# Edge pass: an item's gathers begin when three of the preceding item's four have landed

## The chip, the cores and the metric

The program runs on one core of a Trainium2 chip. A core has a matrix engine (TensorE, PE in the profile), an elementwise engine (VectorE, DVE), an engine for activation functions (ScalarE, ACT), a general engine (GpSimd, POOL) and an engine that mostly starts transfers (SyncE, SP). Each runs its own list of instructions in order; the lists meet at semaphores. Sixteen DMA engines move data between HBM and the on-chip memory. The metric is device time in microseconds (us) of one execution.

## The reference

The input is a graph of 6250 nodes with 256 features and 200,000 edges, sorted by destination. Three blocks are added to the node features, of which only the first matters here, a graph attention with 8 heads of 32:

```python
h = (x @ W.T).reshape(n, H, D)
h_src, h_dst = h[src], h[dst]
alpha = einsum(h_src, a_src) + einsum(h_dst, a_dst)
enc = relu(edge_attr @ edge_W.T + edge_b)
alpha = alpha + sum(enc * h_dst, axis=-1)
alpha = where(alpha >= 0, alpha, 0.2 * alpha)
ex = exp(alpha - segment_max(alpha, dst)[dst])
attn = ex / maximum(segment_sum(ex, dst)[dst], 1e-10)
out = segment_sum(h_src * attn[..., None], dst)
x = x + out + bias + mix(layernorm(x))   # a linear attention block
x = x + ffn(layernorm(x))                # a routed feed-forward block, 8 experts
```

`h[src]` is a gather: each edge needs the row of its source node.

## The kernel before

The kernel runs in stages, one behind the other. First it normalizes the nodes, computes `h` and writes it to HBM as a table, `h_tab`, of 6250 rows of 272 numbers (8 attention sums, then 8 heads of 32 numbers and a one). Next comes the linear attention block. Then, from about 860 to 3400 us, comes the edge pass, which the change touches. The feed-forward block with its routing ends the program.

In the edge pass the edges stand in slices of 512, and the work is cut into 440 items: an item is one slice together with one tile of 125 destination nodes. Four items make a group, and the softmax runs by groups. The engines work on an item in a pipeline that is written out: at step k, TensorE encodes the edges of item k, sums the attention of item k - 2 and adds up the messages of item k - 12; ScalarE applies the relu of item k, and copies the attention sums of the gathered rows of item k - 1 (`keep_asrc`, line 760); VectorE multiplies for item k - 1 and forms the messages of item k - 11 from the gathered rows (`m_msg`, line 1541). The order on each engine is that of the code.

GpSimd does little in this stage but gather. For an item it starts four indirect transfers (line 515), each of which fetches 128 rows of `h_tab`, 1088 bytes a row, to 128 partitions. There are 16 slots of four such tiles, 7 in the buffer `gbuf` and 9 in `al`. A slot is free again when the messages of the item 16 back are used up (`m_used`). The indices come from SyncE in groups of four items (`load_idx`, line 412, two buffers `idx`), which also loads what the softmax needs at the seams (`load_links`, lines 420 and 423).

The landing of a gather counts 16 on the semaphore `gathered[n % NGS]` of its item, so that an item counts 64; there are NGS = 6 of them. Before the first of its four gathers, item n waits until the item six back has landed, until its slot is free, and at the first item of a group until the indices are in. It waits for nothing of the item right ahead of it. Gathers of items 0 to 6 are started before the earlier stage has ended; 7 to 10 just ahead of the edge pass; behind them GpSimd clears the sums (`r1`), and then starts the others. `went_on` counts how far an engine has come, and nobody waits for it.

Of the kernel before, what the change touches and what calls it, by code (L numbers as in the profile page):

```python
# [50 lines left out]
NDT = 4  # L51
RING = 16
RING_B = 7
NGS = 6
LM = 11
HT = 8
NHP = 3
# [15 lines left out]
def wait(eng, sem, value):  # L73

    if isinstance(value, int) and value <= 0:
        return
    eng.wait_ge(sem, value)
# [29 lines left out]
def build_program(nc, io):  # L107
    stack = ExitStack()
    with stack:
        def sem(name):  # L110
            return stack.enter_context(nc.semaphore(name))

        def sems(name, n=2):
            return [sem(f"{name}{i}") for i in range(n)]

        def sb(name, shape, dt=F32, at=stack):
            return at.enter_context(nc.sbuf_tensor(name, shape, dt))
# [4 lines left out]
        h_tab = nc.dram_tensor("h_tab", (N, HR), F32).ap()  # L122
# [27 lines left out]
        idx = [sb(f"idx{q}", [128, 4 * G], I32, gather_mem) for q in range(2)]  # L150

        def slot(n):

            b = n % RING
            if b < RING_B:
                return gbuf[:, 4 * b:4 * b + 4, :]
            at0 = (b - RING_B) * 4 * HR
            return al[:, at0:at0 + 4 * HR].rearrange("p (c w) -> p c w", c=4)
# [155 lines left out]

        went_on = sem("went_on")
        idx_in, gathered, asrc_kept = sems("idx_in"), sems("gathered", NGS), sem("asrc_kept")
        tables_in, tables_made, tables_stored, dst_in = sem("tables_in"), sem("tables_made"), sem("tables_stored"), sem("dst_in")

        wb_in = sem("wb_in")
# [32 lines left out]
        def item_regs(eng, which, first, count=4):  # L352

            top = [NS - 1, T - 1][which]
            return nc.values_load_multi_w_load_instructions(
                items[0:1, ds(which * ITP + first, count)], engines=[eng.engine], min_val=0, max_val=top,
                skip_runtime_bounds_check_because="the table is built within these bounds")[1]
# [27 lines left out]
        def _(sp):  # L385
# [20 lines left out]
            def load_idx(g):  # L406
                s = item_regs(sp, 0, G * g)
                if g >= 2:
                    for n in range(G * (g - 2), G * (g - 1)):
                        sp.wait_ge(gathered[n % NGS], 64 * (n // NGS) + 64)  # L410
                for i in range(G):
                    sp.dma_start(idx[g % 2][:, 4 * i:4 * i + 4], io["src_s"][ds(s[i], 1)].rearrange("s p c -> p (s c)")).then_inc(idx_in[g % 2], 16)

            def load_links(g):
                s = item_regs(sp, 0, G * g)
                wait(sp, x_dif, g - 1)
                for i in range(G):
# [3 lines left out]
                    for a in range(2):  # L421
# [5 lines left out]
                         fill[:, :].unsqueeze(1).to_broadcast([128, NT2, SROW])).then_inc(routed_filled, 16)  # L427
            sp.wait_ge(items_ready, 1)
            load_idx(0)
            load_idx(1)  # L430
            sp.wait_ge(edges_stored, 16 * (len(COMBO) + 1))
            sp.dma_start(pair_i, io["dst_pair"]).then_inc(tables_in, 16)
# [7 lines left out]
            for g in range(2, NG + 2):  # L440
                if g < NG:
                    load_idx(g)
                load_links(g - 2)
# [30 lines left out]
        def _(pool):  # L474
# [29 lines left out]
            def gather(n):  # L504

                g = n // G
                if n % G == 0:
                    pool.wait_ge(idx_in[g % 2], 64 * (g // 2) + 64)
                wait(pool, gathered[n % NGS], 64 * (n // NGS))
                wait(pool, msg_ready, n - RING + 1)  # L510
                wait(pool, m_used, n - RING)
                pool.sem_inc(went_on, 1)
                for c in range(4):
                    k = 4 * (n % G) + c
                    pool.indirect_dma_start(slot(n)[:, c, :], None, h_tab, bass.IndirectOffsetOnAxis(ap=idx[g % 2][:, k:k + 1], axis=0)).then_inc(gathered[n % NGS], 16)  # L515

            for n in range(RING_B):
                gather(n)
# [18 lines left out]
            for n in range(RING_B, RING_B + 4):  # L537
                gather(n)
            clear(r1[:, :], 0.0)
            for n in range(RING_B + 4, ITEMS):  # L540
                gather(n)
# [50 lines left out]
        def _(act):  # L592
# [162 lines left out]

            def keep_asrc(n):
                i = n % G
                act.wait_ge(gathered[n % NGS], 64 * (n // NGS) + 64)
                wait(act, r_ready, n - i - G)
                act.activation(apad[(n // G) % 2].rearrange("p (c i h) -> p c i h", c=4, i=G)[:, :, i, :], slot(n)[:, :, 0:H], ACT.Copy).then_inc(asrc_kept, 1)  # L760

# [51 lines left out]
            for k in range(ITEMS + LM + 2):  # L813
                if k % EB == 0 and k < ITEMS:
                    s_next = item_regs(act, 0, k + EB - 1, EB)
                    t_next = item_regs(act, 1, k + EB - 2, EB + 1)
                if k < ITEMS:
                    e_relu(k)
                if (g := group_at(k, 5)) is not None:
                    g_x(g)  # L820
                if (g := group_at(k, 9)) is not None:
                    g_exp(g)
                if (g := group_at(k, 10)) is not None:
                    g_keep(g)
                if 0 < k < ITEMS - EB + 1:
                    b = k % EB
                    act.wait_ge(d_ready, k)
                    load_item((b - 1) % EB, s_next[b])
                    next_tile(t_next[b + 1], t_next[b])
                if 0 <= k - 1 < ITEMS:  # L830
                    keep_asrc(k - 1)
                if k % G == 0 and 8 <= k < ITEMS + 8:
                    s_dt, t_dt = item_regs(act, 0, k - 8), item_regs(act, 1, k - 8)
                if 0 <= k - 8 < ITEMS:
                    m_dt(k - 8, s_dt[k % G], t_dt[k % G])
                if 0 <= k - 10 < ITEMS:
                    m_oneh(k - 10)
                if (g := group_at(k, 12)) is not None:
                    g_fac(g)
# [363 lines left out]
        def _(v):  # L1203
# [71 lines left out]
            for t in range(T + 1):  # L1275
# [22 lines left out]
                if t in (8, 14):  # L1298
                    n = (8, 14).index(t)
# [235 lines left out]
            def m_msg(n):  # L1535
                g, i = n // G, n % G
                v.wait_ge(ex_kept, g + 1)
                v.wait_ge(gathered[n % NGS], 64 * (n // NGS) + 64)
                wait(v, m_used, n - NM + 1)
                w = ex4[g % 2][:, :].rearrange("p (c i h) -> p c i h", c=4, i=G)[:, :, i, :]  # L1540
                v.tensor_tensor(msg[n % NM][:, :, :].rearrange("p c (h e) -> p c h e", h=H), slot(n)[:, :, 8:HR].rearrange("p c (h e) -> p c h e", h=H),  # L1541
                                w.unsqueeze(3).to_broadcast([128, 4, H, D + 1]), ALU.mult).then_inc(msg_ready, 1)
# [14 lines left out]
            for k in range(ITEMS + LM + 3):  # L1557
# [35 lines left out]
                if 0 <= k - LM < ITEMS:  # L1593
                    m_msg(k - LM)
# [46 lines left out]
            k = [0]  # L1641
# [172 lines left out]
```

## Time and profile before

| | us |
|---|---|
| three runs | 4188.76, 4191.02, 4202.76 |
| median | 4191.02 |
| profiled execution, its own time | 4188.19 |
| its span, first to last instruction | 4186.3 |
| granted clock of TensorE, mean | 0.927 |

| engine | busy us | share of the span | instructions |
|---|---|---|---|
| TensorE | 3492.6 | 83% | 22054 |
| VectorE | 2595.0 | 62% | 6056 |
| ScalarE | 2117.5 | 51% | 5703 |
| GpSimd | 2154.9 | 51% | 2172 |

The shares are means over stages. In the slices of the span that belong to the edge pass, TensorE is busy eight tenths and more, and GpSimd seven. A gather counts as busy on GpSimd only while GpSimd prepares it; the transfer itself goes on behind that on the DMA engines, in the queue called q0, and takes part in no engine's busy time. Idle time is listed with what ended it; "issue" is time in which the engine waited for nothing that the profile shows.

### The profile page before, as it was taken

The numbers are of one execution on the slowest core, as the hardware profiler recorded it, in microseconds if no ns is written. First come the engines' busy times: TensorE is split into PE (matmuls) and PEld (weight loads), VectorE is DVE, ScalarE is ACT, GpSimd is POOL, SyncE is SP. The second block draws the span as 40 slices with busy tenths as digits, with TensorE's granted clock in tenths as the row PEclk, the third lists the DMA queues.
The fourth block names the chain that finished last, engine by engine and source line by source line (L and its number), as shares of the span: only waits on it lengthen the run. The fifth ranks groups of instructions, "written<-read, shape, count | busy, mean of one in ns | idle before, by whom it ended". The sixth has DMA issues, their size and how long they took to land.

```text
span 4186.3 us, 89713 instructions
## 1 busy us (share of the span) xinstructions
PE 3492.6 (83%) x22054; PEld 2423.7 (58%) x22055; DVE 2595.0 (62%) x6056; ACT 2117.5 (51%) x5703; POOL 2154.9 (51%) x2172
## 2 busy tenths in 40 slices
PE   4788899958888888888888888888888859909999
PEld 3447788825555555555555555555555548708888
DVE  5757655557777777777777777777777744401121
ACT  2312333336666666666666666666666635413232
POOL 3302000057777777777777777777777701061111
PEclk8999999979999999999999999999999989959999
DMA  4631011145555555555555555555555520021110
GB/s 151 196 124 46 28 35 35 35 106 133 135 135 136 136 139 139 141 133 139 135 139 140 142 135 138 137 139 140 139 146 142 134 116 30 22 60 38 33 37 27
DMA packets 352311, 449.36 MB, mean 107 GB/s; under 512 B 170970, under 2 KB 275163, under 8 KB 350456
## 3 DMA queue, kind: packets, MB, share of 16 engines
q0 software_dynamic: 95568, 267.78, 26.4%
q10 hardware_dynamic: 108050, 122.83, 9.6%
q1 hardware_dynamic: 148231, 53.53, 5.3%
q8 instruction: 174, 2.85, 0.3%
q14 instruction: 288, 2.36, 0.2%
HBM read 389.57 MB, written 55.13 MB: 106 GB/s over the span
## 4 chain that ended last, share of the span: by engine, by line
PE 78%; issue 10%; DMA 3%; DVE 3%; POOL 2%; ACT 1%; ACTq 1%; SPq 0%; POOLq 0%; DVEq 0%
PE bank L1100 19%; PE bank L1041 16%; PE bank L1062 6%; PE bank L1184 5%; PE bank L1196 5%; PE bank L1144 4%; PE bank L1006 4%; PE bank L1015 4%; PE bank L1031 3%; PE bank L919 1%; PE bank L1065 1%; PE bank L1093 1%; PE bank L959 1%; PE bank L1075 1%; PE bank L1086 1%
## 5 line engine op out<-in xcount | busy, mean ns | idle before, releaser
L515 POOL DMA_INDIRECT al<-h_tab,idx x976 | 1043.2, 1069 | 327.6 <-issue 289.7
L515 POOL DMA_INDIRECT gbuf<-h_tab,idx x784 | 868.4, 1108 | 418.3 <-issue 383.3
L753 ACT ACTIVATE enc<-bank,eb 128x512 f32<-128x512 f32 x880 | 556.2, 683 | 620.4 <-PE bank L1031 474.1
L1041 PE MATMUL bank<-oneh_t,hbt 125*128 125x512 bf16 x2640 | 729.4, 418 | 10.3 <-DVE oneh_t L1452 9.3
L1461 DVE SCALAR_TENSOR_TENSOR prod<-enc,adst,bank 128x512 f32<-128x512 f32 x880 | 629.3, 736 | 7.8 <-PE bank L1041 5.7
L1100 PE MATMUL bank<-msg,oneh 128*125 128x264 f32 x2352 | 594.7, 397 | 6.1 <-DVE r L1550 6.1
L1062 PE MATMUL bank<-prod,hsel 128*32 128x128 f32 x7040 | 292.7, 285 | 328.7 <-issue 327.6
L771 ACT ACTIVATE dist<-iota_n,dtile 128x125 f32<-128x125 f32 x1760 | 550.9, 384 | 0.2
L1100 PEld LDWEIGHTS bank<-msg,oneh 128*125 128x125 f32 x2352 | 462.2, 197 | 127.2 <-issue 17.6
L1062 PEld LDWEIGHTS bank<-prod,hsel 128*32 128x32 f32 x7040 | 173.6, 111 | 487.4 <-issue 484.3
L1041 PEld LDWEIGHTS bank<-oneh_t,hbt 125*128 x2640 | 236.9, 103 | 365.4 <-issue 188.4
L1550 DVE TENSOR_TENSOR r<-r,bank 125x264 f32 x440 | 188.2, 428 | 279.2 <-PE bank L1100 241.8
L1100 PE MATMUL bank<-al,oneh 128*125 128x264 f32 x1168 | 300.3, 401 | 1.1 <-DVE r L1550 1.1
L775 ACT ACTIVATE oneh<-dist 128x500 f32<-128x500 f32 x440 | 272.8, 620 | 14.1 <-PE bank L1100 0.2
L1100 PEld LDWEIGHTS bank<-al,oneh 128*125 128x125 f32 x1168 | 233.3, 200 | 65.0 <-issue 8.5
L524 POOL MEMSET al<- 128x2 f32 (+1 forms) x3 | 0.3, 112 | 516.5 <-DMA accd<-al 516.4
L880 ACT ACTIVATE al<-bank,b1f 128x256 f32<-128x256 f32 x224 | 106.1, 474 | 270.7 <-PE bank L1184 270.7
L1533 DVE TENSOR_TENSOR r<-r,fac 125x264 f32 x110 | 48.2, 438 | 255.5 <-ACT fac L797 255.5
L585 POOL DMA_INDIRECT out_dram<-og,oidx x56 | 54.9, 980 | 290.0 <-DVE og L1706 280.1
L1541 DVE TENSOR_TENSOR msg<-al 128x1056 f32<-128x1056 f32 x163 | 204.0, 1251 | 0.1
L1031 PE MATMUL bank<-att,ew_bf 24*128 24x512 bf16 x880 | 178.4, 402 | 29.0 <-DMA att<-attrx 29.0
L1184 PE MATMUL bank<-al 128*128 128x256 f32 x896 | 200.8, 383 | 0.7 <-ACT al L874 0.7
(255 smaller groups left out, 5647.2 us busy)
## 6 DMA issues: line engine op xcount, KB each, us to landing
dstb<-dst ACTq DMA_DIRECT2D x440, 125.0 KB
al<-pen_d SPq DMA_DIRECT2D x1760, 4.0 KB
att<-attrx ACTq DMA_DIRECT2D x880, 24.0 KB
al<-h_tab,idx POOLq DMA_INDIRECT x976
link<-links SPq DMA_DIRECT2D x880, 0.2 KB
gbuf<-h_tab,idx POOLq DMA_INDIRECT x784
attrx<-al ACTq DMA_DIRECT2D x8, 1176.0 KB, 12.3
hsplit<-hb POOLq DMA_DIRECT2D x25, 375.0 KB, 6.0
```

Of the source, the lines that this page charges most:

```text
L515: pool.indirect_dma_start(slot(n)[:, c, :], None, h_tab, bass.IndirectOffsetOnAxis(ap=idx[g % 2][:, k:k + 1], axis=0)).then_inc(gathered[n ...
L753: m = act.activation(enc[n % 2][:, k, :], bank[k][:, :], ACT.Relu, bias=eb[:, k:k + 1])
L771: m = act.activation(dist[q][:, c, :], iota_n[:, :], ACT.Abs, bias=dtile[n % NDT][:, c:c + 1], scale=-1.0)
L775: act.activation(oneh[n % NM][:, :, :], dist[q][:, :, :], ACT.Relu, bias=1.0, scale=-1.0).then_inc(oneh_ready, 1)
L1031: m = pe.matmul(bank[k][:, :], ew_bf[32 * k:32 * k + 24, k * 128:(k + 1) * 128], att[b][32 * k:32 * k + 24, :], start=True, stop=True)
L1041: m = pe.matmul(bank[2 + 2 * q + k][:, :], hbt[:, ds(t & (HT - 1), 1), a, k * 128:(k + 1) * 128].rearrange("p t c -> p (t c)"), oneh_t[q][ ...
L1062: m = pe.matmul(bank[7][32 * c:32 * c + 32, 0:128], hsel[:, i, :], prod[n % 2][:, k, c * 128:(c + 1) * 128], start=(i == 0 and k == 0), st ...
L1100: m = pe.matmul(bank[6][0:P, 0:HO], oneh[n % NM][:, c, :], msg[n % NM][:, c, :], start=(c == 0), stop=(c == 3))
L1184: m = pe.matmul(bank[FB[j % 4]][:, 0:256], w1f[:, k, j * 128:(j + 1) * 128], xdT[:, k, :], start=(k == 0), stop=(k == KC - 1))
L1196: m = pe.matmul(bank[3 + u][:, 0:C], hT[:, j, u * 128:(u + 1) * 128], wd[:, ds(e[u], 1), j * C:(j + 1) * C].rearrange("p e c -> p (e c)"), ...
L1461: m = v.scalar_tensor_tensor(prod[q][:, k, :], enc[q][:, k, :], adst[:, k:k + 1], bank[2 + 2 * q + k][:, :], ALU.add, ALU.mult)
L1541: v.tensor_tensor(msg[n % NM][:, :, :].rearrange("p c (h e) -> p c h e", h=H), slot(n)[:, :, 8:HR].rearrange("p c (h e) -> p c h e", h=H), ...
```

## The change

A second set of semaphores, `row4_in`, is made. The first three gathers of an item count on `gathered` as before, which now reaches 48 for an item, and the fourth counts on `row4_in`. Whoever waited for all four now waits for both. NGS goes from 6 to 4. On GpSimd, item n no longer waits for all of the item six back, but for the fourth gather of the item four back, and a wait is new: the first three gathers of item n - 1 must have landed. The instructions of all engines, and their order, stay as they were.

```diff
-NGS = 6
+NGS = 4
...
+        row4_in = sems("row4_in", NGS)
...
             def load_idx(g):
...
-                        sp.wait_ge(gathered[n % NGS], 64 * (n // NGS) + 64)
+                        sp.wait_ge(gathered[n % NGS], 48 * (n // NGS) + 48)
+                        sp.wait_ge(row4_in[n % NGS], 16 * (n // NGS) + 16)
...
             def gather(n):
...
-                wait(pool, gathered[n % NGS], 64 * (n // NGS))
+                wait(pool, row4_in[n % NGS], 16 * (n // NGS))
                 wait(pool, msg_ready, n - RING + 1)
                 wait(pool, m_used, n - RING)
+                if n > 0:
+                    pool.wait_ge(gathered[(n - 1) % NGS], 48 * ((n - 1) // NGS) + 48)
                 pool.sem_inc(went_on, 1)
                 for c in range(4):
                     k = 4 * (n % G) + c
-                    pool.indirect_dma_start(slot(n)[:, c, :], None, h_tab, bass.IndirectOffsetOnAxis(ap=idx[g % 2][:, k:k + 1], axis=0)).then_inc(gathered[n % NGS], 16)
+                    landed = gathered[n % NGS] if c < 3 else row4_in[n % NGS]
+                    pool.indirect_dma_start(slot(n)[:, c, :], None, h_tab, bass.IndirectOffsetOnAxis(ap=idx[g % 2][:, k:k + 1], axis=0)).then_inc(landed, 16)
...
             def keep_asrc(n):
...
-                act.wait_ge(gathered[n % NGS], 64 * (n // NGS) + 64)
+                act.wait_ge(gathered[n % NGS], 48 * (n // NGS) + 48)
+                act.wait_ge(row4_in[n % NGS], 16 * (n // NGS) + 16)
...
             def m_msg(n):
...
-                v.wait_ge(gathered[n % NGS], 64 * (n // NGS) + 64)
+                v.wait_ge(gathered[n % NGS], 48 * (n // NGS) + 48)
+                v.wait_ge(row4_in[n % NGS], 16 * (n // NGS) + 16)
```

## Rows read from the trace of the kernel before

**Rows 1.** Chain that ended last, shares of the span by engine.
```profile
PE 78%; issue 10%; DMA 3%; DVE 3%; POOL 2%; ACT 1%; ACTq 1%; SPq 0%; POOLq 0%; DVEq 0%
```

**Rows 2.** Busy time by engine in the middle of the edge pass.
```profile
core 0: us, PE busy (x) PEld busy (x) DVE busy (x) ACT busy (x) POOL busy (x), PEclk, DMA share, GB/s
...
1500.00:2500.00 1000.00, 869.58 (x6247) 538.09 (x6248) 750.64 (x1541) 644.61 (x1804) 770.38 (x706) 0.93 0.57 138
```

**Rows 3.** Groups by line, gathers, 1500 to 2500; busy, mean | idle before, releasers.
```profile
L515 POOL DMA_INDIRECT al<-h_tab,idx x396 | 427.5, 1079 | 126.0 <-issue 116.7 <-PE bank L1100 9.3
L515 POOL DMA_INDIRECT gbuf<-h_tab,idx x310 | 345.4, 1114 | 103.9 <-issue 90.8 <-PE bank L1100 13.1
```

**Rows 4.** Timeline of GpSimd: start, duration; first gathers of items 11 and 439.
```profile
903.89 0.94 POOL L515 DMA_INDIRECT al<-h_tab,idx  x1 [0.82 <-POOL r L524]
...
3337.28 0.94 POOL L515 DMA_INDIRECT al<-h_tab,idx  x1 [0.30 <-issue]
```

**Rows 5.** Timeline of GpSimd, an item's first three gathers, the next item's first.
```profile
2002.39 0.94 POOL L515 DMA_INDIRECT al<-h_tab,idx  x1 [0.30 <-issue]
2003.64 0.95 POOL L515 DMA_INDIRECT al<-h_tab,idx  x1 [0.31 <-issue]
2004.89 1.43 POOL L515 DMA_INDIRECT al<-h_tab,idx  x1 [0.30 <-issue]
...
2008.84 0.94 POOL L515 DMA_INDIRECT al<-h_tab,idx  x1 [1.27 <-PE bank L1100]
```

**Rows 6.** DMA issues by line: operation, count, median us from issue to landing.
```profile
out_dram<-og,oidx POOLq DMA_INDIRECT x56, 2.4
routed<-srow,sidx POOLq DMA_INDIRECT x50, 4.0
```

**Rows 7.** Timeline of GpSimd, two pauses and the gathers around them.
```profile
939.56 1.12 POOL L515 DMA_INDIRECT gbuf<-h_tab,idx  x1 [0.30 <-issue]
944.23 0.94 POOL L515 DMA_INDIRECT gbuf<-h_tab,idx  x1 [3.55 <-PE bank L1100]
...
2054.08 0.95 POOL L515 DMA_INDIRECT gbuf<-h_tab,idx  x1 [0.30 <-issue]
2057.14 0.94 POOL L515 DMA_INDIRECT gbuf<-h_tab,idx  x1 [2.12 <-PE bank L1100]
```

**Rows 8.** DMA queue of the gathers, 2056 to 2056.7: packets, MB, share.
```profile
q0 software_dynamic: 37, 0.09, 34.0%
```

**Rows 9.** DMA queue of the gathers, 943 to 944.2.
```profile
q0 software_dynamic: 3, 0.00, 1.9%
```

**Rows 10.** Timeline of TensorE, a slot-freeing product, and small matmuls at two speeds.
```profile
2005.17 2.78 PE L1100 MATMUL bank<-msg,oneh 128*125 128x264 f32 x8
...
2017.04 0.64 PE L1062 MATMUL bank<-prod,hsel 128*32 128x128 f32 x16
...
2024.47 1.08 PE L1062 MATMUL bank<-prod,hsel 128*32 128x128 f32 x16 [2.66 <-issue]
```

**Rows 11.** Waits over the span: total us, times, longest.
```profile
POOL al L524 <- DMA accd<-al: 516.4, 1, 516.4
...
POOL al L515 <- DMA idx<-src_s_in: 5.1, 1, 5.1
```

**Rows 12.** Lines 760 and 1550: duration min/median/max, first and last start.
```profile
L760 ACT ACTIVATE al<-al x244: 213/229/232, 916.6 to 3362.5; 128x32 f32<-128x32 f32 x122
...
L1550 DVE TENSOR_TENSOR r<-r,bank x440: 415/429/431, 936.7 to 3399.2; 125x264 f32 x147
```

**Rows 13.** Timeline of SyncE's queue, first and last link loads of a group.
```profile
2001.57 1.73 SPq L420 DMA_DIRECT2D al<-pen_d  x4
...
2013.42 1.55 SPq L423 DMA_DIRECT2D link<-links  x2
```

**Rows 14.** Busy time by engine and granted clock, two stretches around a slow item.
```profile
2024.40:2031.90 7.50, 7.43 (x37) 4.18 (x37) 3.65 (x6) 3.85 (x11) 5.70 (x6) 0.58 0.51 132
2031.90:2044.00 12.10, 12.10 (x102) 7.62 (x102) 11.03 (x25) 7.67 (x21) 8.84 (x8) 1.00 0.51 126
```

## The prediction

> **What bounds the kernel now.** I read the chain of work that ended last first: TensorE carries 78% of it [rows 1], which says little about which engine gives way next, so I went to the edge pass alone. In 1500 to 2500 us TensorE is busy 869.58 of 1000 us, VectorE 750.64, ScalarE 644.61, GpSimd 770.38 with 706 instructions, four gathers an item, so 176.5 items [rows 2]. GpSimd's figure misleads. Grouped by line, its gathers are busy 427.5 + 345.4 us there, and idle before them are 126.0 + 103.9 us, of which 207.5 us are "issue", the 0.30 us between one gather and the next, and only 9.3 + 13.1 = 22.4 us a wait for TensorE (the slot 16 items back) [rows 3]. So GpSimd has a free reserve of 22.4 / 176.5 = 0.13 us an item. The reader is to see two engines at one pace: TensorE 87% busy and GpSimd with 2% to give. From the first gather of item 11 to that of item 439, 428 items, GpSimd takes (3337.28 - 903.89) / 428 = 5.686 us an item [rows 4].
>
> **The change part by part.** No engine gets another instruction, and no order changes; only waits do. Four things are edited.
>
> The added wait. Item n's first gather may start only when the first three gathers of item n-1 have landed. On GpSimd nothing but later gathers is queued behind it (and, once, the clearing of the sums); ScalarE's copy at line 760 and VectorE's product at line 1541 wait for those. The loop that it closes runs through GpSimd and the transfers only, so its period is a sum of three terms.
>
> (a) From the start of the first gather to the start of the third. Without a stretched gather this is 2004.89 - 2002.39 = 2.50 us [rows 5]. Some are stretched (1.43 instead of 0.95 us in the same group); the means are 1079 and 1114 ns, weighted 1.094 [rows 3], and with the 0.30 between them the term is 2 x 1.394 = 2.79 us. Where GpSimd stands still for part of each period, fewer starts can fall on whatever stretches them, so I take the middle, 2.65.
>
> (b) From the start of the third gather until its rows are there. The trace gives no landing for gathers. The two other indirect transfers of about the same size (128 x 1 KB, 125 x 1 KB) land 2.4 and 4.0 us after issue, in the median [rows 6]. Two pauses of GpSimd show the gathers themselves: behind the one at 2054.08 nothing starts until 2057.14, behind the one at 939.56 nothing until 944.23 [rows 7]. The queue of the gathers still takes up 37 packets in 2056 to 2056.7 [rows 8] and none in the 1.6 us after that, so there the last packet starts 1.9 to 2.6 us after issue; in the other pause it still takes up 3 in 943 to 944.2 [rows 9], so 3.4 us or more. Bounds 2.4 and 4.0; between them I take the middle, 3.2, since the two pauses lie on either side of it.
>
> The Trainium skill (DMA: Bandwidth & Descriptors, section "Anatomy of one DMA — SWDGE (gpsimd) path") speaks for a shorter one: about 2.0 us fixed and the bytes at 436 GB/s. For 128 x 272 x 4 = 139,264 bytes that is 2.32 us as an estimate from that page, and with the rest of this sum a period of 5.86 us. The trace agrees with it in the quiet pause and not in the other, nor with the 4.0 us of the scatter.
>
> (c) From the last release to the next gather's start. TensorE's product that frees a slot ends at 2005.17 + 2.78 = 2007.95 [rows 10] and the waiting gather starts at 2008.84 [rows 5]: 0.89 us, against 0.30 where nothing is waited for. A transfer's release is not in the trace; I use the same figure.
>
> Period 2.65 + 3.2 + 0.89 = 6.74 us. The old limit, four gathers in a row, is 4 x 1.394 = 5.58 and lies beneath it, so the fourth gather is hidden. Per item 6.74 - 5.686 = 1.05 us is added, over 428 items 451 us.
>
> The ends. Gathers 0 to 6 get longer, but GpSimd then stands 516.4 us until the earlier stage is stored [rows 11], which hides it. Of gathers 7 to 10, the first of item 8 waits for its indices (5.1 us) anyway [rows 11]; two further waits before the clearing cost 2 x (6.74 - 5.00), about 3 us. At the end something comes back: ScalarE now takes item 439's rows at 3362.5 [rows 12], 25.2 us after its first gather started, because the gathers run ahead. If gathers set the pace, the consumers stand and wait, and take them 3.75 + 3.2 + about 0.2 = 7.2 us after that start: 18 us less. From there to the last addition (3399.2) [rows 12] the drain is as before.
>
> The smaller ring of semaphores (4 for 6). A gather now waits for the fourth row of item n-4 instead of all of item n-6. With the new wait three items lie between, some 20 us; cost nothing, and if a landing took longer than that the whole stage would be another.
>
> The split semaphore. ScalarE and VectorE wait on two semaphores where there was one. Both have idle time in the stage [rows 2]; nothing. In case a second wait cost them anything, they are behind the gathers, so it is hidden by the 1.05 us.
>
> SyncE. Its index load waits for the same landings of two groups back, and behind it stand the 24 small transfers of the links, which take from 2001.57 to 2014.97 to issue [rows 13]. With the lead gone, the links of a group come about when VectorE wants them (2 items, 13.5 us, after the landing that frees SyncE). If a few us late, VectorE lags GpSimd by that; nothing on GpSimd waits for it until 16 items are outstanding, and the consumers, at 5.7 us an item, catch up. Nothing in the sum; cover: the 16 slots.
>
> Sum on the profiled execution (4188.19 us, of which 4186.3 are the span): 451 + 3 - 18 = +436, 4624 us. The median of the runs, 4191.02, is 2.8 above that execution, so 4627 us.
>
> With both lower ends (2.50 + 2.4 + 0.89 = 5.79) the change is 45 - 15 = +30, 4221; with both upper ones (2.79 + 4.0 + 0.89 = 7.68) 853 - 15 = +838, 5029.
>
> **The rivals.**
>
> The wait is hidden. If the third gather lands within 2.3 us and no start is stretched, the period is 2.50 + 2.3 + 0.89 = 5.69, and the time stays at about 4190, less at most the 15 us of the ends. For it: the quiet pause [rows 8], and the estimate from the page named above. Against: both medians of indirect transfers [rows 6] and the second pause [rows 9].
>
> TensorE falls to its lower clock. Behind its idle times it runs slower: after 2.66 us of idleness sixteen small matmuls took 1.08 us where they took 0.64 [rows 10], the granted clock of 2024.4 to 2031.9 is 0.58 (between the levels 1.2 and 2.4 GHz), and in those 7.5 us, one item, it was busy 7.43 [rows 14]. If it now idles in every item and stays low, TensorE needs 7.43 us an item and becomes the bound: 428 x (7.43 - 5.686) - 15 = +731, 4922. Against: in that slow stretch it has no idle time left, and at once behind it the granted clock is 1.00 [rows 14], so it recovers by itself.
>
> Faster. A gather that starts late may no longer be stretched: 4 x (1.394 - 1.25) = 0.58 us an item would go, and so would the 0.13 of waiting. The floor is then 4 x 1.25 = 5.00 us an item (TensorE's busy time, 869.58 / 176.5 = 4.93, lies just beneath), and 428 x (5.00 - 5.686) = -294, 3894. It decides only if the third gather lands within 5.00 - 2.50 - 0.89 = 1.61 us, and begins to pay under 2.3; both are below the medians of the other indirect transfers and the second pause [rows 6, 9].
>
> **How the numbers follow.** The gathers set the pace, with a period between 5.8 and 7.7: 0.82. TensorE at its lower clock: 0.10. Hidden: 0.06. Faster: 0.02. Under 0.3% (12 us) a measurement of this kernel can't tell from no change; hidden is that case, the first two are slower. So slower 0.92, same 0.06, faster 0.02. The likeliest is 4627. For the range I go from a period of 6.2 (landing 2.8, little stretched; 4188 + 220 - 15 + 3, about 4400) to 7.5 (landing 3.9 and the mean stretch, or a partly slow TensorE; 4188 + 776 - 15 + 3, about 4950); this leaves out hidden, faster and the outermost landings, together about 2 in 10.
>
> **What would show it.** In the profile after, GpSimd's gathers have a new idle time of 1 to 2.5 us before the first of each item, and 0.30 before the other three; the period from one first gather to the next is 6.2 to 7.5 us; ScalarE's copy at line 760 now waits for the gather; TensorE's share falls to about three quarters; the stages before 860 and after the edge pass keep their lengths. Wrong is the landing term if the idle time before the first gather stays near 0.30 (landing under 2.3), and the loop itself if the idle time appears and the time does not grow, or if TensorE is busy throughout at a clock near 0.5.

## The result and the profile after

The changed kernel takes 4806.4 us (median of 8 runs, 4794.5 to 4818.3), the kernel before 4197.6 us on the same chip: a ratio of 1.145, with an interval of 1.143 to 1.147. The forecast was 4627 us. The profiled execution took 4807.3 us, its span is 4805.4, 619.1 us more than before.

The busy times of the middle of the edge pass, in the columns of [rows 2] (line numbers of the changed kernel are 5 to 7 higher):

```profile
core 0: us, PE busy (x) PEld busy (x) DVE busy (x) ACT busy (x) POOL busy (x), PEclk, DMA share, GB/s
...
1500.00:2500.00 1000.00, 770.28 (x4971) 458.36 (x4970) 601.66 (x1225) 511.74 (x1434) 580.87 (x561) 0.86 0.43 110
```

TensorE was busy 869.58 us there and is now busy 770.28; GpSimd issues 561 gathers where it issued 706. No engine is busy for more than 77% of that stretch now. What GpSimd waits for stands in the groups by line, to be laid beside [rows 3] (busy, mean ns | idle before them, and what ended it):

```profile
L520 POOL DMA_INDIRECT al<-h_tab,idx x309 | 324.4, 1050 | 222.3 <-DMA al<-h_tab,idx 115.8 <-issue 79.3 <-DMA gbuf<-h_tab,idx 15.4
L520 POOL DMA_INDIRECT gbuf<-h_tab,idx x252 | 257.5, 1022 | 197.1 <-DMA gbuf<-h_tab,idx 87.7 <-issue 64.4 <-DMA al<-h_tab,idx 26.5
```

The wait for TensorE's slot (9.3 + 13.1 us) is gone, and 245.4 us of waiting for gathers' transfers have come (115.8 + 15.4 + 87.7 + 26.5), ahead of 124 of the 140 items that start there. A few waits the profile still puts down to TensorE or VectorE, such as this one (start, duration, operation, idle before it):

```profile
2018.77 0.94 POOL L520 DMA_INDIRECT gbuf<-h_tab,idx  x1 [2.54 <-PE bank L1106]
```

For a wait on several semaphores it names the one that moved last, even where the count that was needed had been reached long before. The slots were not late: over items 17 to 439 the product that frees an item's slot had ended at least 15.2 us before that item's first gather (32.3 in the median). By the records of the semaphores, the last of the three landings ahead of this row came at 2017.88, 0.89 us before it, as in the rows that name a transfer. GpSimd's timeline shows where in an item the waits stand:

```profile
908.73 0.94 POOL L520 DMA_INDIRECT al<-h_tab,idx  x1 [0.82 <-POOL r L529]
...
2025.82 0.94 POOL L520 DMA_INDIRECT al<-h_tab,idx  x1 [2.36 <-DMA gbuf<-h_tab,idx]
2027.06 0.94 POOL L520 DMA_INDIRECT al<-h_tab,idx  x1 [0.30 <-issue]
2028.31 0.94 POOL L520 DMA_INDIRECT al<-h_tab,idx  x1 [0.30 <-issue]
2029.56 0.94 POOL L520 DMA_INDIRECT al<-h_tab,idx  x1 [0.30 <-issue]
2032.89 1.29 POOL L520 DMA_INDIRECT al<-h_tab,idx  x1 [2.38 <-DMA al<-h_tab,idx]
...
3973.36 0.95 POOL L520 DMA_INDIRECT al<-h_tab,idx  x1 [1.50 <-DVE al L1548]
```

An idle time of about 2 us stands ahead of each item's first gather, 0.30 ahead of the other three. The first and last of these rows are items 11 and 439, which answer to [rows 4]: (3973.36 - 908.73) / 428 = 7.160 us an item, against 5.686. The chain of work that ended last, in 2020 to 2048 us, is this loop and nothing else (start, length, what; "issue" is GpSimd between two instructions):

```profile
2025.82 0.94 POOL al L520
...
2027.06 0.94 POOL al L520
2028.01 0.30 issue
2028.31 3.69 DMA al<-h_tab,idx
...
2032.15 0.74 issue
2032.89 1.29 POOL al L520
...
2034.48 0.94 POOL al L520
2035.43 0.30 issue
2035.73 4.85 DMA al<-h_tab,idx
...
2040.73 0.74 issue
2041.47 0.94 POOL al L520
...
2044.81 2.94 DMA al<-h_tab,idx
```

The reader sees the three terms one after the other: first to third start, 2028.31 - 2025.82 = 2.49 us; the landing, here 3.69, 4.85 and 2.94 us after the start of a third gather; and from the landing to the next first gather 2032.89 - 2028.31 - 3.69 = 0.89 us. Where a wait is put down as at 2018.77, the chain that the profile draws leaves this loop for TensorE or for SyncE's links, so its shares over the whole span, against [rows 1], understate the loop:

```profile
DMA 24%; PE 18%; POOL 15%; issue 14%; SPq 6%; DVE 2%; POOLq 1%; ACT 0%; DVEq 0%; ACTq 0%
```

The end of the stage is read from the copy that takes item 439's rows and the last addition (duration min/median/max, first and last start), beside [rows 12]:

```profile
L766 ACT ACTIVATE al<-al x244: 212/229/232, 919.5 to 3981.3; 128x32 f32<-128x32 f32 x122
...
L1557 DVE TENSOR_TENSOR r<-r,bank x440: 414/429/431, 939.5 to 4019.1; 125x264 f32 x147
```

So all 619 us have a place. The first gather of item 11 comes 4.8 us later; the 428 items take 3064.6 - 2433.4 = 631.2 us more; the copy takes item 439's rows 3981.3 - 3973.4 = 7.9 us after its first gather, where it was 25.2, which gives back 17.3; and from that copy to the end of the span it is 824.1 us against 823.8. 4.8 + 631.2 - 17.3 + 0.3 = 619.

### The profile page after: what moved, and what is told of

It reads as the page before. It is cut to its first block, busy times and chain, and to the rows that moved or that the text cites. A ratio compares the mean times of both kernels' runs of the same rounds, so it can differ in the third digit from the quotient of the medians.

```text
span 4805.4 us, 90483 instructions
## 1 busy us (share of the span) xinstructions
PE 3723.8 (77%) x22054; PEld 2512.9 (52%) x22055; DVE 2608.1 (54%) x6056; ACT 2117.9 (44%) x5703; POOL 2090.8 (44%) x2172
## 3 DMA queue, kind: packets, MB, share of 16 engines
q8 instruction: 174, 2.85, 0.2%
## 4 chain that ended last, share of the span: by engine, by line
DMA 24%; PE 18%; POOL 15%; issue 14%; SPq 6%; DVE 2%; POOLq 1%; ACT 0%; DVEq 0%; ACTq 0%
DMA al<-h_tab,idx 12%; DMA gbuf<-h_tab,idx 9%; POOL al L520 8%; POOL gbuf L520 6%; PE bank L1190 4%; PE bank L1202 4%; PE bank L1150 4%; SPq L422 3%; SPq L425 2%; PE bank L1106 2%; PE bank L1047 2%; DMA link<-links 1%; SPq L414 1%; PE bank L1068 1%; DMA routed<-srow,sidx 1%
## 5 line engine op out<-in xcount | busy, mean ns | idle before, releaser
L520 POOL DMA_INDIRECT gbuf<-h_tab,idx x784 | 816.6, 1042 | 736.8 <-issue 361.6
L1068 PE MATMUL bank<-prod,hsel 128*32 128x128 f32 x7040 | 321.9, 306 | 712.7 <-DVE prod L1467 434.7
L1047 PE MATMUL bank<-oneh_t,hbt 125*128 125x512 bf16 x2640 | 841.4, 468 | 11.5 <-DVE oneh_t L1458 11.1
L1068 PEld LDWEIGHTS bank<-prod,hsel 128*32 128x32 f32 x7040 | 192.9, 118 | 875.7 <-issue 872.7
L1106 PE MATMUL bank<-msg,oneh 128*125 128x264 f32 x2352 | 621.3, 410 | 4.7 <-DVE r L1557 4.7
L1106 PEld LDWEIGHTS bank<-msg,oneh 128*125 128x125 f32 x2352 | 489.2, 208 | 145.1 <-issue 32.3
L1047 PEld LDWEIGHTS bank<-oneh_t,hbt 125*128 x2640 | 258.0, 111 | 444.5 <-issue 313.0
L1485 DVE TENSOR_TENSOR_SCAN al<-al 128x128 f32<-128x128 f32 x110 | 46.9, 426 | 560.9 <-DMA link<-links 560.8
L529 POOL MEMSET al<- 128x2 f32 (+1 forms) x3 | 0.3, 112 | 508.4 <-DMA accd<-al 508.3
L1037 PE MATMUL bank<-att,ew_bf 24*128 24x512 bf16 x880 | 197.4, 445 | 29.7 <-DMA att<-attrx 29.7
L1021 PE MATMUL bank<-r 128*125 128x256 f32 x800 | 200.3, 379 | 0.0
```

What stands on the lines that cost most here:

```text
L1021: m = pe.matmul(bank[3 + u][0:P, 0:C], f1[:, j, u * P:(u + 1) * P], w2m[:, j, :], start=(j == 0), stop=(j == JF - 1))
L1037: m = pe.matmul(bank[k][:, :], ew_bf[32 * k:32 * k + 24, k * 128:(k + 1) * 128], att[b][32 * k:32 * k + 24, :], start=True, stop=True)
L1047: m = pe.matmul(bank[2 + 2 * q + k][:, :], hbt[:, ds(t & (HT - 1), 1), a, k * 128:(k + 1) * 128].rearrange("p t c -> p (t c)"), oneh_t[q][ ...
L1068: m = pe.matmul(bank[7][32 * c:32 * c + 32, 0:128], hsel[:, i, :], prod[n % 2][:, k, c * 128:(c + 1) * 128], start=(i == 0 and k == 0), st ...
L1106: m = pe.matmul(bank[6][0:P, 0:HO], oneh[n % NM][:, c, :], msg[n % NM][:, c, :], start=(c == 0), stop=(c == 3))
```

## The experiments

The theory: the loop of three issues, a landing and the hand-over sets the pace, and the 179 us that the forecast lacks lie in the size of its terms. The rivals: something else in the change costs time (the split semaphore, the shorter ring, SyncE's links that now come late), or a colder TensorE does. All ratios are to the kernel before, with their 95% interval; all diffs are against the changed kernel.

**The change without its new wait.** The wait goes from the item right ahead to the item four back.

```diff
-                if n > 0:
-                    pool.wait_ge(gathered[(n - 1) % NGS], 48 * ((n - 1) // NGS) + 48)
+                wait(pool, gathered[n % NGS], 48 * (n // NGS))
```

> The changed kernel, with the new wait on the item right ahead put four items back; the split semaphore, the ring of four and the two waits on ScalarE and VectorE stay. Theory (the loop of GpSimd and the landing sets the pace): the loop is open again, 0.30 us before the first gather of most items, period about 5.69 us, time as before, 4180 to 4210 us. Rival (the split semaphore or the smaller ring costs something on ScalarE, VectorE or SyncE): some of the 609 us stays, 4250 us or more.

4198.4 against 4192.3 us, ratio 1.002 (1.000 to 1.004). GpSimd waits for no transfer in 1500 to 2500:

```profile
L519 POOL DMA_INDIRECT al<-h_tab,idx x396 | 432.3, 1092 | 123.6 <-issue 123.6
L519 POOL DMA_INDIRECT gbuf<-h_tab,idx x314 | 344.8, 1098 | 101.5 <-issue 101.5
```

The split of the semaphore, the ring of four and the second wait on ScalarE and VectorE cost nothing that can be measured. The whole loss is the one wait.

**Two of the four instead of three.**

```diff
...
-                    pool.wait_ge(gathered[(n - 1) % NGS], 48 * ((n - 1) // NGS) + 48)
+                    pool.wait_ge(gathered[(n - 1) % NGS], 32 * ((n - 1) // NGS) + 32)
...
-                    landed = gathered[n % NGS] if c < 3 else row4_in[n % NGS]
+                    landed = gathered[n % NGS] if c < 2 else row4_in[n % NGS]
...
```

The lines left out count the other waits accordingly, 32 on each semaphore.

> Item n waits for two of the preceding item's four instead of three (two count on the first semaphore, two on the second). Theory: per item the larger of four gathers in a row (5.48 us to the next first start) and 1.40 (first start to second start) + landing + 0.89. With the landings of the changed kernel (quartiles 2.83 at the low end, 3.04, 3.93, 4.99 us at the high end) the mean is 5.85 to 5.95 us, 4260 to 4330 us. Rival (a wait on a transfer costs its hand-over whichever transfer it is): within 2% of the changed kernel, 4710 to 4900 us.

4372.2 us, ratio 1.042 (1.040 to 1.044); the period from item 11 to 439 is 6.150 us. The direction is right; the time lies 42 us above the upper end that was expected. The loop itself is the expected one: 227 items of 16 to 438 have all 32 landing records of their first two gathers, and for these the larger of the four gathers in a row and of issue, landing and 0.89 gives 6.12 us an item, as measured. What was off is the landing, which the expectation had borrowed from the changed kernel: it is 3.76 us in the mean here (3.82 in the median), where the recorded ones there are 3.45 (3.04). Why it is longer was not tested. Over the whole span, what ended GpSimd's idle time ahead of gathers (us, times):

```profile
  DMA al<-h_tab,idx: 109.0, 75
  DMA gbuf<-h_tab,idx: 86.8, 64
  PE bank L1106: 50.1, 43
  DVE msg L1548: 21.4, 14
  DVE al L1548: 8.2, 5
```

The last three, 79.7 us, read like a wait for the slot 16 items back. They are landings too: the slot had been free for at least 1.8 us, and 20.8 in the median, when the first gather of an item started.

**All four instead of three.**

```diff
                     pool.wait_ge(gathered[(n - 1) % NGS], 48 * ((n - 1) // NGS) + 48)
+                    pool.wait_ge(row4_in[(n - 1) % NGS], 16 * ((n - 1) // NGS) + 16)
```

> Item n waits for all four of the preceding item. Theory: from the first start to the fourth 4.16 us, then landing 3.46 and 0.89, period 8.5 us, 428 x (8.5 - 5.686) = +1204, 5330 to 5420 us. If the transfers of other queues get in the way less because fewer gathers are in flight, the landing is nearer 3.0, period 8.05, 5200 us. Rival (the consumers' own wait for the links sets the pace, not the gathers): little above the changed kernel, under 4950 us.

5429.0 us, ratio 1.296 (1.293 to 1.299), period 8.576 us; 8.5 were expected, and a time of at most 5420. One more gather in the loop adds 8.576 - 7.160 = 1.42 us, about one issue (1.04 + 0.30) and a little. Busy times and granted clock of the stage:

```profile
1500.00:2500.00 1000.00, 666.21 (x4131) 389.49 (x4128) 501.03 (x1022) 427.47 (x1193) 475.30 (x468) 0.80 0.36 91
```

TensorE's granted clock falls further, to 0.80, and it is idle a third of the time: a lower clock came with more idle time, and did not set the pace.

**Two items back instead of one.**

```diff
-                if n > 0:
-                    pool.wait_ge(gathered[(n - 1) % NGS], 48 * ((n - 1) // NGS) + 48)
+                if n > 1:
+                    pool.wait_ge(gathered[(n - 2) % NGS], 48 * ((n - 2) // NGS) + 48)
```

> The wait stays, but on three of the four of the item two back. Theory: the loop then spans two items, (2.80 + 3.46 + 0.89) / 2 = 3.6 us an item, under the 5.48 us of four gathers in a row; the landing is hidden but in rare cases, and the time is that of the kernel before, 4180 to 4215 us. Rival (a wait on a fresh landing costs its hand-over of 0.89 instead of 0.30 us anyway): 428 x 0.59 = 253, about 4440 us.

4201.6 against 4199.7 us, ratio 1.001 (1.000 to 1.002). In 1500 to 2500 the wait decides almost nowhere:

```profile
L520 POOL DMA_INDIRECT al<-h_tab,idx x396 | 426.6, 1077 | 123.9 <-issue 120.6 <-DMA al<-h_tab,idx 2.7 <-PE bank L1106 0.3
```

The same landing, waited for one item later, is free: two items' issues lie over it instead of one.

**The links ahead of the indices on SyncE.** VectorE now waits for SyncE's links, 560.8 us in 104 places:

```profile
DVE al L1485 <- DMA link<-links: 560.8, 104, 8.7
```

```diff
             for g in range(2, NG + 2):
+                load_links(g - 2)
                 if g < NG:
                     load_idx(g)
-                load_links(g - 2)
```

> The changed kernel, with SyncE's links of a group issued ahead of the index load that waits for landings. In the changed kernel VectorE waits 5.2 us in each group for the links (182.3 us in 140 items). Theory: the gathers set the pace and that wait lies in the shade of the 16 slots; it goes, and the time stays, 4780 to 4830 us. Rival (the late links are a second loop that sets the pace): 182.3 / 140 = 1.30 us an item less, 428 x 1.30 = 557, about 4250 us.

4892.1 us, ratio 1.167 (1.165 to 1.169): 86 us slower than the changed kernel, which neither theory had. VectorE's wait for links is gone altogether, so that wait was in the shade of the gathers, and the rival by which it set the pace falls. The loop's period is 7.392 us, its first to third start 2.89 and from there to the next first gather 4.51 (2.80 and 4.35 in the changed kernel). So issue and landing both became longer when only SyncE's small loads changed places; the next experiments ask what they meet.

**Edge loads of one partition.** In the changed kernel 306 items of 16 to 438 have all 48 landing records of their first three gathers. Sorted by the bytes that ScalarE's load queue (q10) moved 1.0 to 2.8 us after the third gather's start, the landing came this long after that gather's end, in the mean: no bytes, 1.91 us (146 items); up to 20 KB, 2.27 (36); 20 to 60 KB, 2.66 (32); 60 to 100 KB, 2.96 (35); more, 3.31 (57). The queues during two landings of the chain above (packets, MB, share of the 16 engines), first the one of 4.85 us, 2036.7 to 2040.6:

```profile
q0 software_dynamic: 137, 0.39, 35.4%
q10 hardware_dynamic: 144, 0.12, 14.4%
q1 hardware_dynamic: 408, 0.02, 7.1%
```

and then the one of 2.94 us, 2045.8 to 2047.8, in which q10 has no packet:

```profile
q0 software_dynamic: 71, 0.18, 37.1%
q1 hardware_dynamic: 74, 0.01, 3.1%
```

That is a correlation. SyncE's queue (q1) shows no such order: 2.47 us with no bytes of it in that stretch (136 items), 2.36 with some (170). The experiment takes the loads of ScalarE's queue away:

```diff
-            def load_item(b, s):
-                act.dma_start(dstb[b][:, :], dst16[ds(s * SE, SE)].partition_broadcast(P)).then_inc(item_in[b // 2], 16)
+            def load_item(b, s, p=1, q=1):
+                act.dma_start(dstb[b][0:p, :], dst16[ds(s * SE, SE)].partition_broadcast(p)).then_inc(item_in[b // 2], 16)
...
-                    act.dma_start(att[b][32 * a:32 * a + 24, :], attrx[:, ds(s * SE, SE)]).then_inc(item_in[b // 2], 16)
+                    act.dma_start(att[b][32 * a:32 * a + q, :], attrx[0:q, ds(s * SE, SE)]).then_inc(item_in[b // 2], 16)
...
-                load_item(b, s0[b])
+                load_item(b, s0[b], P, 24)
```

> The changed kernel, whose loads of an item's edges on ScalarE's queue fetch, from the fifth item on, one partition instead of 125 and one instead of 24 each (some 173 KB less an item; the edges' own data is then stale, so that part of the computation is left out). The loads are still started at the same places. Theory (those loads delay the third gather where they meet it): the mean landing falls from 3.46 to the least that the changed kernel shows, 2.8 to 2.9 us, the period from 7.16 to about 6.55, 428 x 0.61 = 261 us less, 4500 to 4600 us. Rival (the landing's spread comes from VectorE's product or from the gathers themselves): 4760 to 4850 us.

4652.6 us, ratio 1.108 (1.105 to 1.110): 154 us faster than the changed kernel, with a period of 6.789 us. From third start to the next first gather the mean falls from 4.35 to 4.04 us, so the landing from 3.46 to 3.15; the median of the recorded landings falls from 3.04 to 2.84. The loads do stretch the landings. The size was expected larger (4500 to 4600). A tail stays: in 15 of 318 items q10 still moves over 100 KB (the node tiles, which were left as they are), and there the landing comes 3.13 us after the end, against 1.93 in the 186 items with none. Spread over all items that is under 0.06 us. The third gather's own issue, still stretched to 1.07 us in the mean, adds some 0.13; what makes up the rest of the tail was not separated.

**A shorter product on VectorE.** Some gathers take up to 2.15 us where most take 0.94. If VectorE's widest product stretches them, a shorter one must not. Line 1548's product, two inputs wide, is cut to a quarter:

```diff
-                v.tensor_tensor(msg[n % NM][:, :, :].rearrange("p c (h e) -> p c h e", h=H), slot(n)[:, :, 8:HR].rearrange("p c (h e) -> p c h e", h=H),
-                                w.unsqueeze(3).to_broadcast([128, 4, H, D + 1]), ALU.mult).then_inc(msg_ready, 1)
+                e = 4 if n < NM else 1
+                v.tensor_tensor(msg[n % NM][:, 0:e, :].rearrange("p c (h e) -> p c h e", h=H), slot(n)[:, 0:e, 8:HR].rearrange("p c (h e) -> p c h e", h=H),
+                                w[:, 0:e].unsqueeze(3).to_broadcast([128, e, H, D + 1]), ALU.mult).then_inc(msg_ready, 1)
```

> The changed kernel, whose product of messages on VectorE covers, from the fourth item on, one of the four chunks of an item (three quarters of the messages are left out), so that it takes about a quarter of its 1.25 us. Theory (a gather that starts while that product runs is stretched): first to third start falls from 2.80 to 2.50 to 2.60 us, the landing stays near 3.4, period about 6.9, 428 x 0.25 = 107 us less, 4640 to 4760 us; the phase of the loads against the gathers may shift, which was worth 86 us in the run with the links first. Rival (the product stretches nothing): 4780 to 4830 us.

4728.8 us, ratio 1.127 (1.125 to 1.130): 78 us faster than the changed kernel. The gathers' mean goes from 1050 and 1022 ns to nearly the unstretched duration:

```profile
L520 POOL DMA_INDIRECT al<-h_tab,idx x324 | 313.6, 968 | 237.8 <-DMA al<-h_tab,idx 135.7 <-issue 82.0 <-DMA gbuf<-h_tab,idx 10.6
L520 POOL DMA_INDIRECT gbuf<-h_tab,idx x254 | 243.4, 958 | 207.7 <-DMA gbuf<-h_tab,idx 104.2 <-issue 66.0 <-DMA al<-h_tab,idx 20.2
```

First to third start falls from 2.80 to 2.60 us, third start to next first gather stays at 4.35. 0.20 us an item, 84 us over 428: the product is what stretches the issue (over items 16 to 438 the longest gather takes 1.25 us now, where it took 2.15), and of the loop's terms it touches (a) alone.

**Both at once.** The edge loads of one partition and the short product together.

```diff
+            def load_item(b, s, p=1, q=1):
...
+                e = 4 if n < NM else 1
...
```

> The small loads and the short product together (both leave out what they leave out alone). Theory: all three terms at their undisturbed size, 2.52 + 2.85 + 0.89 = 6.26 us, 428 x 0.90 = 385 us less than the changed kernel, 4380 to 4470 us; still above the kernel before, because the least loop is longer than its 5.69 us. Rival (something else in the stage sets the pace, the links or TensorE at a lower clock): 4600 us or more.

4528.7 us, ratio 1.080 (1.078 to 1.082), some 60 us above the expectation: first to third start is 2.60 us, but third start to next first gather 3.92, so a landing of 3.03 in the mean and not the 2.85 that was expected of a quiet queue. What lengthens it there was not separated. The period is 6.513. The gain on the changed kernel is 278 us, more than the 154 + 78 = 232 of the two edits alone. Even so the loop stays above the 5.686 us of the kernel before.

**Links first, with small edge loads.**

```diff
+                load_links(g - 2)
                 if g < NG:
                     load_idx(g)
-                load_links(g - 2)
...
+            def load_item(b, s, p=1, q=1):
...
```

> The small loads (same computation left out as in the run with the small loads alone) and the links first. The links first alone cost 86 us, which neither theory had. Theory: the consumers, no longer held by the links, start the loads of their items at another moment, and these meet the third gather more often; without the large loads the order of the links then makes no difference, ratio to the kernel before 1.100 to 1.116 as with the small loads alone (1.108). Rival (the index loads come later and GpSimd waits for them, or another direct cost of that order): the 2% stay, 1.12 to 1.14.

4680.0 us, ratio 1.115 (1.111 to 1.118). With the edge loads at full size, links first cost 7.392 - 7.160 = 0.23 us an item (99 us over 428 items); with small ones 6.839 - 6.789 = 0.05 (21 us), and by the medians 86 and 27 us. Most of that loss goes with the edge loads. It is the part in the landing: third start to next first gather grew by 0.16 us with the full loads and fell by 0.04 with the small ones. The part in the issue stays: first to third start grew by 0.08 and 0.10. That loads and third gathers meet more often with the links first, as the expectation had it, is not enough: the items whose third gather meets over 100 KB go from 75 to 104 of 423, worth some 0.04 us an item as an estimate from the landings listed above. The first gather of item 11 also comes 8 to 10 us later (918.6 for 908.7, 919.5 for 911.9), since the indices come behind the links. What makes up the rest is open.

## Why the prediction was right, and where its sizes were not

**The mechanism held.** The loop through GpSimd and the transfers sets the pace: the loss goes without the wait (1.002), goes when the loop spans two items (1.001), and grows by one issue when a fourth landing is waited for (1.296). Every sign that was named came: idle time ahead of the first gather of each item (mean 1.98 us, from the starts of items 16 to 438), 7.16 us for a period of 6.2 to 7.5, TensorE 77% busy. ScalarE's copy now waits for gathers:

```profile
  DMA al<-h_tab,idx: 155.6, 96
  DMA gbuf<-h_tab,idx: 96.5, 61
```

**Term (a), first to third start, 2.65: too small.** 2.80 was measured, slightly over the upper bound of 2.79. The step that failed is "where GpSimd stands still for part of each period, fewer starts can fall on whatever stretches them". They fall on it nearly as often: over the starts of items 16 to 438 this term is 2.83 us in the kernel before and 2.80 in the changed one, and 2.60 once the product is short. Besides, 0.37 us and not 0.30 stand behind the first gather in the mean. It cost 0.15 x 428 = 64 us.

**Term (b), the landing, 3.2: too small.** 3.46 was measured. The bounds of 2.4 and 4.0 held the mean, but the middle was argued from two pauses, one of them quiet, as if they were equal cases. An undisturbed landing is 2.8 us in the median; about half of the items in the list above meet loads of ScalarE, and these make it longer. It cost 0.26 x 428 = 111 us. "The trace gives no landing for gathers" holds for the views of it alone: the semaphore records of the kernel before have all 64 increments of 104 items of 16 to 439, and in these the fourth gather lands 3.59 us after its start in the mean (2.76 to 5.70). Read there, the term would have come out 0.13 too large and not 0.26 too small. The estimate from the Trainium skill (DMA: Bandwidth & Descriptors, section "Anatomy of one DMA — SWDGE (gpsimd) path"), 2.32 us, lies below every one of the 306 recorded landings, of which the shortest is 2.72: as a price of an undisturbed gather it was 0.4 too low here.

**Term (c), the hand-over, 0.89: right.** It was taken from the release of a slot, and holds for a landing: the median from the last landing to the next first gather is 0.891 us.

**The ends: right.** +4.8 and -17.3 against +3 and -18. GpSimd's wait ahead of the clearing is 508.3 us where it was 516.4 [rows 11], so it did hide the longer gathers of items 0 to 6:

```profile
POOL al L529 <- DMA accd<-al: 508.3, 1, 508.3
```

(a) and (b) together are 175 us, and 619 - 436 = 183 had to be explained; the rest is the start and end, and rounding.

**The links: right that they cost nothing, for the reason given.** They came later than "a few us" (up to 8.7), and nothing on GpSimd waited for it: the slots were free 15.2 us ahead at the least.

**The rivals.** Hidden needed a landing within 2.3 us; none was recorded. TensorE's granted clock did fall in the stage, from 0.93 to 0.86 (its two levels are 1.2 and 2.4 GHz), but with 230 of 1000 us idle it was not what came last. Faster needed 1.61 us.

## What to carry to other kernels

A wait on a transfer that has just been issued closes a loop of issue, landing and hand-over; set its period against the pace before, and ask how many items the loop spans: one item back cost 14.5%, two cost nothing that could be measured. Price a landing in the traffic that it will meet, and not by the quietest place in the trace. A wait that lies in the shade is no reserve: the order of loads that took VectorE's away made this kernel 86 us slower. And where a wait names several semaphores, ask of each when its count was reached, before believing the releaser that the profile names.

## What the runs showed of the hardware

- A gather of 128 rows x 1088 bytes lands 2.7 us after its start at the least and 2.8 in the median when no load of ScalarE's queue moves beside it; with over 100 KB there the landing comes 3.31 us after the gather's end where it comes 1.91 without.
- From the landing to the start of the gather that waits for it GpSimd takes 0.89 us, of which 0.74 lie behind its wait instructions; without a wait that decides, 0.30.
- GpSimd's issue of a gather takes 0.94 us alone and up to 2.15 us beside VectorE's wide product; cutting that product to a quarter brought the mean from 1050 to 968 ns in the one buffer and from 1022 to 958 in the other.
